# Low part of x on VectorE, chunk sums on GpSimd one step later, and one layer-2 bias as a seed from ScalarE

**Trace summary.** One profiled execution on the slowest core, in us unless ns is written; L12 is line 12 of the kernel. 1 busy time (PEld: TensorE's weight loads), 2 busy tenths in 40 slices (PEclk: granted clock), 3 DMA queues, 4 the chain that ended last, 5 costly groups with the idle time before them and its releaser, 6 DMA issues.

```text
span 2553.1 us, 53977 instructions
## 1 busy us (share of the span) xinstructions
PE 2411.3 (94%) x14252; PEld 2025.2 (79%) x14252; DVE 2318.2 (91%) x5410; ACT 1806.3 (71%) x3962; POOL 1742.9 (68%) x1606
## 2 busy tenths in 40 slices
PE   1699999999999999999999999789999999999997
PEld 1488888888888788888888887568888888888886
DVE  6799999999998899999999998669999999999998
ACT  0488989998988899889998987545444444444444
POOL 3476777777777677776777776547777777777775
PEclk9899999999999999999999999899999999999999
DMA  6397666555666755666555655345555555554442
GB/s 115 96 254 220 188 183 190 184 181 187 185 184 178 170 182 181 189 184 189 184 181 184 187 185 166 119 127 153 152 150 151 148 148 147 147 147 142 136 126 60
DMA packets 229635, 419.88 MB, mean 164 GB/s; under 512 B 48628, under 2 KB 153204, under 8 KB 229308
## 3 DMA queue, kind: packets, MB, share of 16 engines
q1 hardware_dynamic: 177516, 323.17, 37.2%
q0 software_dynamic: 51200, 94.10, 18.1%
q10 hardware_dynamic: 864, 2.01, 0.6%
HBM read 248.41 MB, written 181.85 MB: 169 GB/s over the span
## 4 chain that ended last, share of the span: by engine, by line
DVE 28%; issue 27%; ACT 20%; PE 20%; DMA 2%; DVEq 1%; ACTq 1%; SPq 0%; POOLq 0%; POOL 0%
DVE st_d L818 10%; PE psum L1261 7%; ACT zg L669 7%; ACT xt_hi L653 6%; PE psum L1294 4%; DVE work L979 3%; ACT ht_hi L641 3%; ACT xt L652 3%; DVE mv_d L829 2%; DVE work L985 2%; PE psum L1285 2%; PE psum L1149 2%; DVE work L966 1%; DVE zg L807 1%; DVE ht_lo L797 1%
## 5 line engine op out<-in xcount | busy, mean ns | idle before, releaser
L520 POOL TENSOR_TENSOR xt_lo<-xt,xt_hi 128x512 fp32r<-128x512 f32 x392 | 510.8, 1323 | 336.5 <-ACT xt_hi L653 336.5
L979 DVE SCALAR_TENSOR_TENSOR work<-work,psum 128x1024 f32<-128x1024 f32 x400 | 486.1, 1215 | 11.7 <-issue 10.8
L985 DVE TENSOR_REDUCE work<-work 128x256 f32<-128x1024 f32 x400 | 486.3, 1216 | 7.0
L1138 PE MATMUL psum<-root_hi,ht_lo 128*128 128x256 f32 x1568 | 437.1, 279 | 0.0
L1138 PE MATMUL psum<-root_lo,ht_hi 128*128 128x256 f32 x1568 | 437.0, 279 | 0.0
L1138 PE MATMUL psum<-root_hi,ht_hi 128*128 128x256 f32 x1568 | 436.8, 279 | 0.0
L669 ACT ACTIVATE zg<-zg,nb_d,rs_d 128x256 f32<-128x256 f32 (+1 forms) x784 | 410.1, 613 | 1.3 <-DVE nb_d L837 1.3
L1261 PE MATMUL psum<-root_sb,work 128*128 128x256 f32 x1600 | 380.5, 381 | 4.3 <-ACT work L749 4.3
L807 DVE TENSOR_TENSOR zg<-psum,xg 128x512 f32<-128x512 f32 x392 | 269.9, 689 | 93.8 <-PE psum L1138 74.2
L641 ACT ACTIVATE ht_hi<-psum 128x512 fp32r<-128x512 f32 x392 | 233.9, 597 | 136.1 <-PE psum L1122 88.4
L1261 PEld LDWEIGHTS psum<-root_sb,work 128*128 128x128 f32 x1600 | 289.7, 191 | 35.9 <-ACT work L749 4.6
(11 more groups left out here) (122 smaller groups left out, 5256.2 us busy)
## 6 DMA issues: line engine op xcount, KB each, us to landing
xg<-in_x SPq DMA_DIRECT2D x195, 512.0 KB, 5.6
out_y<-zg SPq DMA_DIRECT2D x195, 512.0 KB
src_rows<-work SPq DMA_DIRECT2D x200, 128.0 KB, 4.2
agg<-work SPq DMA_DIRECT2D x200, 128.0 KB
work<-src_rows SPq DMA_DIRECT2D x200, 128.0 KB, 2.1
work<-agg SPq DMA_DIRECT2D x200, 128.0 KB, 2.1
trow<-typ_slots SPq DMA_DIRECT2D x16, 600.0 KB, 5.4
work<-in_x,src_sb POOLq DMA_INDIRECT x200, 5.4
```

Of the source, the lines that this page charges most:

```text
L520: nc.gpsimd.tensor_tensor(xt_lo[:, b, k, 0:4 * m], xt[:, k, 0:4 * m], xt_hi[:, b, k, 0:4 * m].bitcast(F32), ALU.subtract).then_inc(xt_spli ...
L979: nc.vector.scalar_tensor_tensor(out_ap, four, scalar, w_ap, op, ALU.mult).then_inc(e.prod, 1)
L985: nc.vector.tensor_reduce(msg[:, b, :].rearrange("p (b o) -> p o b", o=4), prod[:, b, :].rearrange("p (o b i) -> p o b i", o=4, i=4), AX.X ...
L1138: last = nc.tensor.matmul(psum[0:m, ZB, a * D:(a + 1) * D], part[:, j, t * m:(t + 1) * m], root[:, j, :], start=False, stop=(a == 1 and j ...
```

**Old kernel.**

| what | value |
|---|---|
| median of 3 runs | 2551.86 us (2548.44 to 2552.41) |
| the profiled execution's own time | 2555.01 us |
| its span in the profile | 2553.1 us |
| mean granted TensorE clock | 0.986 of full |
| TensorE busy | 2411.3 us, 94% |
| VectorE busy | 2318.2 us, 91% |
| ScalarE busy | 1806.3 us, 71% |
| GpSimd busy | 1742.9 us, 68% |

**Computes.**

```python
def rgcn_layer(x, src, dst, edge_type, W, root, bias):
    xj = x[src]
    out = x @ root + bias
    for r, Wr in enumerate(W):
        mask = edge_type == r
        s = segment_sum(xj * mask[:, None], dst, N)
        h = s / maximum(segment_sum(mask, dst, N), 1)[:, None]
        out = out + einsum('nbi,bio->nbo', h.reshape(N, 64, 4), Wr).reshape(N, 256)
    return out

h = relu(rgcn_layer(x, src, dst, typ, W1, root1, bias1))
y = layernorm(x + rgcn_layer(h, src, dst, typ, W2, root2, bias2))
```

**Patch.**

- The low part of x (x minus its rounded high part) is computed by VectorE straight from PSUM and no longer by GpSimd from an SBUF copy; ScalarE's copy into that buffer goes away, and TensorE's transposes wait for the subtraction in place of the copy.
- The sum of products over four inputs, one VectorE reduction, becomes two GpSimd additions (`add_halves`, `add_pairs`).
- The chunk's carry rows, aggregate, copy and store come one step later than its messages (`late`).
- The bias of layer 2's second half is written into PSUM by ScalarE (`seed_z`); that of the first half remains a matmul. The layer-1 seed is a broadcast copy.
- The order within `step` changes on TensorE, ScalarE and VectorE, and ScalarE normalises the group before in two parts.

The diff, cut to its core:

```diff
@@ -570,26 +561,38 @@
             for k in range(A_LEAD):
                 src_gather(Idx(k))
             pool.wait_ge(scan_ready, 3)
-            low_x(Idx(2), 0)
-            low_x(Idx(2), 1)
-            pool.wait_ge(xt_split, 6)
             split_w(pool, nc.gpsimd, 1, w2_split)
             pool.wait_ge(w2_split, 5)
             pool.wait_ge(tables_ready, 1)
             nc.gpsimd.memset(xd[:, :, :], 0.0).then_inc(xd_set, 1)
             pool.wait_ge(fill_out, 16)
+            def add_halves(n):
+
+                four = prod[:, n.at % 2, :].rearrange("p (k i) -> p k i", i=4)
+                pool.wait_ge(ea.prod, n.at + 1)
+                nc.gpsimd.tensor_tensor(four[:, :, 0:2], four[:, :, 0:2], four[:, :, 2:4],
+                                        ALU.add).then_inc(ea.half, 1)
+
+            def add_pairs(n):
+
+                b = n.at % 2
+                four = prod[:, b, :].rearrange("p (o b i) -> p o b i", o=4, i=4)
+                pool.wait_ge(ea.half, n.at + 1)
+                if n.at >= 2:
+                    pool.wait_ge(ea.agg, n.at - 1)
+                nc.gpsimd.tensor_tensor(msg[:, b, :].rearrange("p (b o) -> p o b", o=4), four[:, :, :, 0],
+                                        four[:, :, :, 1], ALU.add).then_inc(ea.red, 1)
+
             slots_done = 0
             for k in range(NG + 1):
-                g3 = Idx(k + 3)
                 ns = (k,) if k < SINGLE else (2 * k - SINGLE, 2 * k - SINGLE + 1)
                 if k >= SINGLE + PAIRED:
                     ns = ()
-                if not past(g3):
-                    low_x(g3, 0, size(g3))
-                    low_x(g3, 1, size(g3))
                 for n in ns:
+                    add_halves(Idx(n))
                     if n + A_LEAD < NCH:
                         src_gather(Idx(n + A_LEAD))
+                    add_pairs(Idx(n))
                 while slots_done < min(2 * NCH, 2 * (k + 1) if k < SINGLE else 2 * SINGLE + 4 * (k + 1 - SINGLE)):
                     (slot_scatter if slots_done < NCH else slot_gather)(Idx(slots_done % NCH, None, 8))
                     slots_done += 1
...
@@ -641,34 +644,38 @@
                 nc.scalar.activation(ht_hi[:, j, 0:4 * m], psum[:, HT[j], 0:4 * m],
                                      ACT.Relu).then_inc(h_copied, 1)
 
-            def xt_copy(g, k, m=P):
+            def high_x(g, k, m=P):
 
                 b = g.at % 2
                 if g.at >= 2:
                     act.wait_ge(h_done, g.times(2, -2))
-                if g.at >= 1:
-                    act.wait_ge(xt_split, g.times(2, k - 1))
                 act.wait_ge(xt_done, g.times(2, 1 + k))
-                nc.scalar.copy(xt[:, k, 0:4 * m], psum[:, XT[k], 0:4 * m])
                 nc.scalar.copy(xt_hi[:, b, k, 0:4 * m], psum[:, XT[k], 0:4 * m]).then_inc(xt_copied, 1)
 
+            def seed_z(g, m=P):
+
+                act.wait_ge(z_added, g.times(2, 1))
+                nc.scalar.copy(psum[0:m, ZB, :].rearrange("p (a d) -> p a d", a=2),
+                               b2_seed[0:m, :].unsqueeze(1).broadcast_to([m, 2, D])).then_inc(z_seeded, 1)
+
             def seed(g, j, m=P):
 
                 act.wait_ge(h_split, g.times(2, j - 1))
-                nc.scalar.activation(psum[:, HT[j], 0:4 * m], ones_r[:, 0:4 * m].bitcast(F32), ACT.Copy,
-                                     scale=b1_cols[:, j:j + 1]).then_inc(seeded, 1)
+                nc.scalar.copy(psum[:, HT[j], 0:4 * m],
+                               b1_cols[:, j:j + 1].broadcast_to([P, 4 * m])).then_inc(seeded, 1)
 
             def deviation(g, m=P):
                 act.wait_ge(aggr_done, g.times(4, 4))
                 nc.scalar.activation(sd_d[0:m, :], mv_d[0:m, :, 1], ACT.Sqrt,
                                      bias=eps_col[0:m, :]).then_inc(sd_done, 1)
 
-            def normalise(g, m=P):
+            def normalise(g, q, m=P):
                 act.wait_ge(nb_done, g.times(1, 1))
-                for t in range(4):
+                for t in (2 * q, 2 * q + 1):
                     last = nc.scalar.activation(zg[0:m, g.at % 2, t, :], zg[0:m, g.at % 2, t, :],
                                                 ACT.Identity, bias=nb_d[0:m, t:t + 1], scale=rs_d[0:m, t:t + 1])
-                last.then_inc(y_done, 1)
+                if q:
+                    last.then_inc(y_done, 1)
 
             def aggregate_copy(n):
                 act.wait_ge(ea.agg, n.times(1, 1))
@@ -686,29 +693,31 @@
                     source = ao[0:2, (n.at - 1) % 2, :]
                 nc.scalar.copy(msg[0:2, n.at % 2, :], source).then_inc(ea.carry, 1)
 
-            def step(g, ns):
-                g1, g2, g3 = g.plus(1), g.plus(2), g.plus(3)
+            def step(g, ns, late):
+                before, g1, g2, g3 = g.plus(-1), g.plus(1), g.plus(2), g.plus(3)
+                if g.at > 0:
+                    normalise(before, 0, size(before))
+                seed_z(g, size(g))
                 if not past(g1):
                     relu(g1, 0, size(g1))
-                if ns:
-                    carry_rows(ns[0])
+                if g.at > 0:
+                    normalise(before, 1, size(before))
                 if not past(g1):
                     relu(g1, 1, size(g1))
+                for n in late[0:1]:
+                    carry_rows(n)
                 if not past(g2):
                     seed(g2, 0, size(g2))
-                if ns:
-                    aggregate_copy(ns[0])
-                if not past(g2):
                     seed(g2, 1, size(g2))
+                for n in late[0:1]:
+                    aggregate_copy(n)
+                if not past(g3):
+                    high_x(g3, 0, size(g3))
+                    high_x(g3, 1, size(g3))
                 deviation(g, size(g))
-                if not past(g3):
-                    xt_copy(g3, 0, size(g3))
-                    xt_copy(g3, 1, size(g3))
-                if len(ns) > 1:
-                    carry_rows(ns[1])
-                normalise(g, size(g))
-                if len(ns) > 1:
-                    aggregate_copy(ns[1])
+                for n in late[1:2]:
+                    carry_rows(n)
+                    aggregate_copy(n)
 
             def sum_copy(p):
                 t, k = p // PIECES, p % PIECES
...
@@ -797,6 +808,15 @@
                 nc.vector.scalar_tensor_tensor(ht_lo[:, j, 0:4 * m], psum[:, HT[j], 0:4 * m], 0.0,
                                                ht_hi[:, j, 0:4 * m].bitcast(F32), ALU.max,
                                                ALU.subtract).then_inc(h_split, 1)
+
+            def low_x(g, k, m=P):
+
+                b = g.at % 2
+                dve.wait_ge(xt_copied, g.times(2, 1 + k))
+                if g.at >= 2:
+                    dve.wait_ge(h_done, g.times(2, -2))
+                nc.vector.tensor_tensor(xt_lo[:, b, k, 0:4 * m], psum[:, XT[k], 0:4 * m],
+                                        xt_hi[:, b, k, 0:4 * m].bitcast(F32), ALU.subtract).then_inc(xt_split, 1)
 
             def add_x(g, q, m=P):
 
@@ -990,46 +1010,50 @@
                 dve.wait_ge(a_x_in[n.at % 4], n.inn(4))
                 messages(ea, n, xe[:, n.at % 4, :], 1.0, ALU.mult)
 
-            def step(g, ns):
-                g1 = g.plus(1)
+            def step(g, ns, late):
+                g1, g2 = g.plus(1), g.plus(2)
                 more = not past(g1)
                 add_x(g, 0, size(g))
-                if ns:
-                    chunk_messages(ns[0])
-                    sum_messages(ea, ns[0])
-                add_x(g, 1, size(g))
+                for n in ns[0:1]:
+                    chunk_messages(n)
+                if len(ns) > 1:
+                    suffix_matrix(ea, ns[0])
+                if not past(g2):
+                    low_x(g2, 0, size(g2))
+                    low_x(g2, 1, size(g2))
                 if more:
                     low_h(g1, 0, size(g1))
+                    low_h(g1, 1, size(g1))
+                add_x(g, 1, size(g))
                 statistics(g, 0, size(g))
-                if more:
-                    low_h(g1, 1, size(g1))
-                if len(ns) > 1:
-                    suffix_matrix(ea, ns[1])
-                    chunk_messages(ns[1])
-                    sum_messages(ea, ns[1])
+                for n in ns[1:2]:
+                    chunk_messages(n)
                 statistics(g, 1, size(g))
                 before_moments(g)
                 moments(g, size(g))
                 if g.i is None and g.at + 1 < TYPE_PIECES:
                     mark_types(g.at + 1)
-                if ns and not past_chunks(ns[-1].plus(1)):
-                    suffix_matrix(ea, ns[-1].plus(1))
+                for n in ns[-1:]:
+                    suffix_matrix(ea, n)
                 scales(g, size(g))
 
             mark_runs()
             scan_forward()
             scan_backward()
             split_roots()
+            low_x(Idx(0), 0)
+            low_x(Idx(0), 1)
             scan_carries()
             mark_types(0)
```

(86 more changed lines are left out.)

**Outcome.** The edit cost 17.9% of the run time.

The changed kernel takes 3005.78 us (median of 4 runs, 3005.5 to 3012.28), the kernel before 2550.15 us beside it: the ratio is 1.1792, with a 95% interval of 1.1772 to 1.1813, slower by 456 us. The forecast was 2890 us with a range up to 2980: the sign was right, the size too small.

The account below looks back on a forecast made before the run. TensorE was taken to bound the main stage; a group takes 7.82 - 0.23 + 2.15 = 9.7 us against an average 8.0, so 195 groups lose 341 us: 2551.9 + 341 = 2893, rounded to 2890 us, range 2780 to 2980.

Parts of the forecast that it names:

- The mechanism: Main stage: ht_hi's one buffer makes both relus wait for layer 2's second half; with both layer-1 halves ahead, TensorE waits.
- TensorE was full before: Main stage, kernel before: TensorE bounds it, one node group taking 7.82 us with its matmuls back to back.
- one bias matmul (0.23 us): Main stage, each group: the change takes one bias matmul, 0.23 us, from TensorE.
- The chain of relu, two normalise operations, relu, low part, addition, about 3.8 us: From the end of layer 2's second half to the start of the next first half: about 3.8 us with handoffs.
- The wait of 2.15 us: Within that chain of about 3.8 us TensorE has 1.68 us of work and waits about 2.15 us a group.
- 1.68 us of weights, aggregate and transposes: TensorE's only work between layer 2's second half and the next first half, 1.68 us a group.
- nearly the same: The carry rows behind the second relu hold the aggregate back too, its end nearly that of the chain; no size given.
- The time of a group, 9.7 us: Main stage of the changed kernel: 7.82 - 0.23 + 2.15 = 9.7 us a group.
- a mean of before (8.0): Kernel before: a group averages 8.0 us, 50 groups in a 400 us stretch; each loses about 1.75 us.
- the forecast's 341: Whole main stage: 195 groups losing about 1.75 us each, 341 us, added to 2551.9 us.
- of like size: VectorE loses 1.2 us, gains two subtractions of about 0.69; GpSimd gets lighter; ScalarE's copy becomes a seed of like size.
- The other side, 2507 us: Waits overlap more, TensorE stays full, 195 bias matmuls of 0.23 us are saved: 2507 us; chance of faster 0.05.

**Why the direction was right and the range too low.**

**The main cause.** The change is 456 us slower because of the order within a step, and not because of the work that it moves between engines. With all moved parts kept and an order near the old one the kernel took 2569.6 us, 1.0035 of the kernel before (1.0024 to 1.0046). With TensorE's order alone changed in the kernel before, both layer-1 halves ahead of layer 2's second half, it took 2774.0 us against 2552.2, so 222 us, about half of the loss, come without any moved part. The other half was not reproduced without the moved parts; with them, half a normalisation between the two relus, which also delays the carry copy, is a large share: with it moved behind the seeds, and four buffers for y, the kernel took 2745.9 us. The mechanism is the one forecast: one hidden buffer makes both relus wait for layer 2's second half, and TensorE then lacks work. In the changed kernel it waits about 2 us before the aggregate in every group, 361.5 us in 178 groups.

**What bounds the kernel.** That TensorE was full before, at 7.82 us a group, held. Without one bias matmul (0.23 us) the prediction gave its work 7.59 us in the changed kernel. A group without a second wait or a lower clock (a clean group, 10.02 us) has 7.89 (10.02 - 2.13): 0.3 us more, most of it at the weights and the aggregate, on either side of the wait.

**The chain of relu, two normalise operations, relu, low part, addition, about 3.8 us.** Right within 0.15: in that clean group 3.65 us lie between the end of layer 2's second half (1016.00) and the end of the addition (1019.65).

**The wait of 2.15 us.** Its size was right (2.13 in the clean group, 2.2 in the median one), its place was not. The prediction let TensorE do its 1.68 us of weights, aggregate and transposes inside the chain and put the aggregate's end at "nearly the same" point. The aggregate is held by the carry copy behind the second relu, so aggregate and transposes (1.33 us, 1018.75 to 1020.07) come after the wait, and TensorE goes on with the next bias 0.4 us behind the addition. With the carry copy moved ahead of the relus the stretch from the weights to the next bias fell from 4.20 to 3.76 us on average, but the kernel took 3015.4 us, no less than the change: other waits and a lower clock gave the gain back.

**The time of a group, 9.7 us: the step that failed.** The sum 7.82 - 0.23 + 2.15 was too small. The group takes 10.26 us between 500 and 900 us (39 groups in 400 us), and 10.37 over 178 groups of the main stage. By the starts of matmuls between 500 and 900 us:

| stretch on TensorE, us | forecast | median | mean |
|---|---|---|---|
| layer 1 and layer 2's second half | 4.16 | 4.22 | 4.26 |
| weights, wait, aggregate, transposes | 3.83 | 3.99 | 4.20 |
| bias and layer 2's first half | 1.75 | 1.73 | 1.77 |
| sum | 9.74 | 9.94 | 10.23 |

So 0.2 us are handoffs and the place of the wait. The 0.3 us between median and mean lie mostly between the weights and the next layer 1, and are the slower matmuls of the next paragraph; the sum put them at nothing. It also took a clean group (9.74) against a mean of before (8.0) that holds disturbances, where a clean group of before takes 7.82: that alone is 0.18 us a group, 35 us. In all 195 x (10.26 - 8.0) = 441 us, against the forecast's 341.

**The clock, not in the sum at all.** From 500 to 900 us the mean granted clock is 0.97, where the kernel before has 1.00. With the levels 1.00 and 0.50, 6% of the time, 24 us, ran at the lower one; at full clock that work would take 12 us, so 0.3 us for each of 39 groups, an estimate from this row. Over the 178 groups the mean is 0.96, which gives 0.4 us a group in the same way. The wait for the carry copy is by itself enough for it: from 500 to 900 us TensorE waited 81.6 us for the carry and 0.6 us for a bias seed, and the clock fell seven times, each time near the end of a wait of about 2 us for the carry. Stores of y add to it elsewhere (waits of 1.43 us for the seed, whose addition waited for a store, and of 1.98 us for the carry, then 0.51 of full), but TensorE waited only 14.4 us for the seed in all 178 groups. Four buffers for y were not tried on the change itself. In the variant with the later normalisation, where the addition waited for a store in every group, they took the kernel from 3135.8 us and a mean clock of 0.89 to 2745.9 us and 1.00.

**VectorE, GpSimd and ScalarE, "of like size".** Right in the sum: with the order put back the kernel is 8 us slower than before (2569.6 against 2561.5 us). But that is 37 us more in 178 groups with one chunk each (8.08 against 7.87 us) and 24 us less in the last seven, most with two chunks (72.0 against 96.1 us). And the 0.23 us that the prediction took off for the bias matmul are no gain there. Layer 2 has to wait for the addition of x and the seed behind it, 0.26 us in one group looked at: a seed by another engine saves only if its bank comes free early enough.

**The other side, 2507 us.** Not reached by any variant; the nearest was 2569.6 us.

**What to carry to other kernels.**

When a change reorders an engine's program, find the single-buffered tile that the slowest chain goes through, list what each engine does between its release and its next use, and add the operations that stand in program order between two links of the chain: those, too, are on it. Then look for the next ring: shortening one wait moved the stop to a buffer of y, to a bias seed, or to an addition, and one such edit alone made the kernel slower (3135.8 us) until the other ring was opened as well (2745.9 us). On a full TensorE add the clock to the price of a wait, even of a single wait of 2 us a group, and compare like with like: a clean group with a clean group, or a mean with a mean.

**What the runs showed of the hardware that was not expected.**

- The granted clock of TensorE fell to half after single waits of about 2 us. In the changed kernel, 500 to 900 us, TensorE waited once a group, nearly always 2.0 to 2.1 us, and the clock fell near the end of seven of these waits and stayed at 1.00 in the other groups. In the variant with the later normalisation it fell with waits of 2.2 to 2.5 and of 0.6 to 0.7 us in groups of 12 us. With one wait of about 1.1 us in nine (the later normalisation with four buffers for y) the mean was 1.00.
- A 512 KB store of y landed up to 8.7 us behind its issue in the changed kernel (median 2.8), and held its buffer that long.
- GpSimd's strided f32 addition with 128x512 results took 1037 ns; its contiguous subtraction with an fp32r output took 1295 ns in the kernel before, on tiles of the same size.
- ScalarE's seed as a copy took 585 ns for 128x512 (580 with a broadcast column), against 692 ns for the same area as an activation with a scale.
